# Scores of two graphs as four 32-row tiles in four PSUM banks, keys masked by two evacuations, and a new order of steps

### Which function is being tuned?

```python
q = split_heads(x @ Wq.T); k = split_heads(x @ Wk.T); v = split_heads(x @ Wv.T)
scores = einsum('bhqd,bhkd->bhqk', q, k) / sqrt(16) + log(adjacency + 1e-06)[:, None]
out = einsum('bhqk,bhkd->bhqd', softmax(scores, axis=-1), v)
x = layernorm(x + merge_heads(out) @ Wo.T)
```

### What does the change do?

The four banks `Q[0]` to `Q[3]` replace `S0`, `S1`, `M0` and `M1`. Scores are now made for two graphs in one step, by 16 matmuls in place of 4: 32 contraction rows (2 heads) and 256 columns each, one row tile per bank. Maximum, exponentials, transposes and adjacency products go bank by bank (2 heads of 2 graphs), interleaved in the order that `attention_steps` lists. The value, output and projection steps of the two graphs use the same four banks, so the second pair's scores wait for the first pair's `y2`. The 8 key DMAs per group are gone: two evacuations of the key matmul with a 0/1 scale per partition write the masked keys `km`, half as many columns as before. All four `MERGE` strings are new. Counters, names and the preparation follow. The core of the diff:

```diff
 def attention_steps(half):
     at = (1, half)
     out = [(*at, "te", 0), (*at, "x1_t", 0), (*at, "qkv", 0)]
-    for b in range(GB):
-        out += [(*at, "s", b), (*at, "max", b), (*at, "t", b), (*at, "p", b)]
-        if b == 2:
-            out += [(*at, "on", 0), (*at, "wo", 0)]
-        out += [(*at, "a", b)]
-        if b == 1:
-            out += [(*at, "u", 0)]
-    return out + [(*at, "u", 1), (*at, "on", 1), (*at, "wo", 1)]
+    for w in range(PAIRS):
+        out += [(*at, "s", w)]
+        for kind, j in (("max", 0), ("max", 1), ("t", 0), ("max", 2), ("t", 1), ("p", 0), ("max", 3), ("t", 2), ("p", 1),
+                        ("t", 3), ("p", 2), ("p", 3)):
+            out += [(*at, kind, BANKS * w + j)]
+        out += [(*at, kind, w) for kind in ("a", "u", "on", "wo")]
+    return out
...
-        SS = ctx.enter_context(nc.psum_tensor("SS", [P, 2 * 512], F32))
-        S0, S1 = SS[:, 0:512], SS[:, 512:1024]
-        M0, M1, M2, RT, RA, RB = (bank(n) for n in ("M0", "M1", "M2", "RT", "RA", "RB"))
+        Q = [bank(f"Q{j}") for j in range(BANKS)]
+        M2, RT, RA, RB = (bank(n) for n in ("M2", "RT", "RA", "RB"))
...
-            def spread_keys(g, it):
-                wait(sp, "k_t", it, g + 1)
-                for h in range(HEADS):
-                    r = slice(DH * h, DH * h + DH)
-                    sp.dma_start(km[g][r, :, h % HALF, :], kT[g][r, :, :]).then_inc(km_in[g], 16)
...
                     wait(act, "k_mm", it, g + 1)
-                    act.activation(cols(kT[g]), S0[:, :], ACT.Copy).then_inc(S["k_t"], 1)
+                    for i in range(2):
+                        act.activation(km[g][:, :, i, :], Q[1][:, :].rearrange("p (b k) -> p b k", b=GB), ACT.Copy,
+                                       scale=slot_p[:, i:i + 1]).then_inc(S["k_t"], 1)
                     wait(act, "q_mm", it, g + 1)
-                    act.activation(cols(qT[g]), S1[:, :], ACT.Copy).then_inc(S["q_t"], 1)
+                    act.activation(cols(qT[g]), Q[2][:, :], ACT.Copy).then_inc(S["q_t"], 1)
                 elif kind == "max":
-                    wait(act, "s_neg", it, n + 1)
-                    for h in range(HEADS):
-                        S_ = S0 if h < GB else S1
-                        ins = act.activation(e_s[:, h, :], S_[:, (h % GB) * P:(h % GB + 1) * P], ACT.Exp,
-                                             bias=s_ng[:, h:h + 1])
-                        if h % GB == GB - 1:
-                            ins.then_inc(S["e_act"], 1)
-                elif kind == "a" and k % 2:
-                    wait(act, "av_mm", it, n + 1)
-                    act.activation(o_ts[:, :, :, :].rearrange("p a h q -> p (a h q)"), M0[:, :], ACT.Copy).then_inc(S["o_t"], 1)
+                    wait(act, "s_neg", it, BANKS * PAIRS * g + k + 1)
+                    j = k % BANKS
+                    for c in range(4):
+                        ins = act.activation(e_s[:, j, c, :], Q[j][:, c * P:(c + 1) * P], ACT.Exp, bias=s_ng[:, j, c:c + 1])
+                    ins.then_inc(S["e_act"], 1)
...
+            after(dve.tensor_reduce(head_p[:, :], ident[:, :].rearrange("p (h r) -> p h r", h=HEADS), AX_X, ALU.add))
+            after(dve.tensor_reduce(slot_p[:, :], head_p[:, :].rearrange("p (a i) -> p i a", i=2), AX_X, ALU.add))
...
                 elif kind == "max":
-                    wait(dve, "s_mm", it, n + 1)
-                    dve.tensor_reduce(s_ng[:, :], SS[:, :].rearrange("p (h k) -> p h k", h=HEADS), AX_X, ALU.max, negate=True)\
+                    wait(dve, "s_mm", it, PAIRS * g + k // BANKS + 1)
+                    j = k % BANKS
+                    dve.tensor_reduce(s_ng[:, j, :], Q[j][:, :].rearrange("p (c k) -> p c k", c=4), AX_X, ALU.max, negate=True)\
                         .then_inc(S["s_neg"], 1)
                 elif kind == "p":
                     wait(dve, "adj_te", it, g + 1)
-                    for j, S_ in enumerate((S0, S1)):
-                        wait(dve, "et_mm", it, 2 * n + j + 1)
-                        dve.tensor_tensor(p_s[:, GB * j:GB * j + GB, :], S_[:, :].rearrange("p (h q) -> p h q", h=GB),
-                                          adjTe[g][:, k, :].unsqueeze(1).broadcast_to([P, GB, P]), ALU.mult).then_inc(S["p_t"], 1)
+                    wait(dve, "et_mm", it, BANKS * PAIRS * g + k + 1)
+                    w, j = k // BANKS, k % BANKS
+                    dve.tensor_tensor(p_s[:, j, :, :].rearrange("p (b h) q -> p b h q", b=2),
+                                      Q[j][:, :].rearrange("p (b h q) -> p b h q", b=2, h=2),
+                                      adjTe[g][:, 2 * w:2 * w + 2, :].unsqueeze(2).broadcast_to([P, 2, 2, P]), ALU.mult)\
+                        .then_inc(S["p_t"], 1)
                 elif kind == "u":
...
-                    wait_before(pe, "on_t", it, g)
+                    wait_before(pe, "o_t", it, g)
...
+                    wait_before(pe, "o_n", it, g)
+                    pe.matmul(Q[1][:, :], wT[:, WK, :], cols(xT[g]), start=True, stop=True).then_inc(S["k_mm"], 1)
+                    wait_before(pe, "on_t", it, g)
+                    pe.matmul(Q[2][:, :], wT[:, WQ, :], cols(xT[g]), start=True, stop=True).then_inc(S["q_mm"], 1)
...
                 elif kind == "s":
                     if k == 0:
-                        wait(pe, "k_t", it, g + 1)
+                        wait(pe, "k_t", it, 2 * g + 2)
                         wait(pe, "q_t", it, g + 1)
-                        pe.wait_ge(km_in[g], (it + 1) * (16 * HEADS))
+                        wait(pe, "v_p", it, g + 1)
                     else:
-                        wait(pe, "p_t", it, 2 * n)
-                    for j, S_ in enumerate((S0, S1)):
-                        r = slice(HALF * DH * j, HALF * DH * (j + 1))
-                        ins = pe.matmul(S_[:, :], qT[g][r, k, :], km[g][r, k, :, :].rearrange("p h k -> p (h k)"),
-                                        start=True, stop=True)
+                        wait(pe, "y2", it, PAIRS * g + k)
+                    for b in range(2):
+                        for j in range(BANKS):
+                            r = slice(2 * DH * j, 2 * DH * (j + 1))
+                            ins = pe.matmul(Q[j][:, 2 * P * b:2 * P * (b + 1)], qT[g][r, 2 * k + b, :],
+                                            km[g][r, 2 * k + b, :, :].rearrange("p h k -> p (h k)"), start=True, stop=True)
                     ins.then_inc(S["s_mm"], 1)
                 elif kind == "t":
-                    for j, S_ in enumerate((S0, S1)):
-                        wait(pe, "e_act", it, 2 * n + j + 1)
-                        for h in range(GB):
-                            ins = turn(S_[:, h * P:(h + 1) * P], e_s[:, GB * j + h, :])
-                        ins.then_inc(S["et_mm"], 1)
+                    wait(pe, "e_act", it, BANKS * PAIRS * g + k + 1)
+                    j = k % BANKS
+                    for c in range(4):
+                        ins = turn(Q[j][:, c * P:(c + 1) * P], e_s[:, j, c, :])
+                    ins.then_inc(S["et_mm"], 1)
...
+                    wait(pe, "p_t", it, BANKS * (PAIRS * g + k + 1))
+                    for b in range(2):
+                        for h in range(HEADS):
+                            c = b * 2 * P + (h // GB) * P
+                            r = NS * (h % GB)
+                            ins = pe.matmul(Q[0][r:r + NS, c:c + P], vp[g][:, 2 * k + b, h, :], p_s[:, h // 2, 2 * b + h % 2, :],
+                                            start=True, stop=True)
```

More of the change, by code:

```diff
@@ L28 @@
 SCALE = float(DH) ** -0.5
-HALF = HEADS // 2
+BANKS = 4
+PAIRS = GB // 2
 PER = dict(
@@ L34 @@
     ln1=3 * NG, ln1_pow=NG, ln2=3 * NG, ln2_pow=NG, ln3=3 * NG, ln3_pow=NG, x1=NG, x2=NG,
-    adjt_mm=NG, adj_t=NG, adj_te=NG, x1t_mm=NG, x1_t=NG, x1_b=NG, k_mm=NG, q_mm=NG, v_mm=NG, k_t=NG, q_t=NG, v_p=NG,
-    s_mm=GB * NG, s_neg=GB * NG, e_act=2 * GB * NG, et_mm=2 * GB * NG, p_t=2 * GB * NG,
-    av_mm=GB * NG, o_t=2 * NG, u_mm=2 * NG, den=2 * NG, o_n=2 * NG, ont_mm=2 * NG, on_t=2 * NG, wo_mm=2 * NG, y2=2 * NG,
+    adjt_mm=NG, adj_t=NG, adj_te=NG, x1t_mm=NG, x1_t=NG, x1_b=NG, k_mm=NG, q_mm=NG, v_mm=NG, k_t=2 * NG, q_t=NG, v_p=NG,
+    s_mm=PAIRS * NG, s_neg=BANKS * PAIRS * NG, e_act=BANKS * PAIRS * NG, et_mm=BANKS * PAIRS * NG, p_t=BANKS * PAIRS * NG,
+    av_mm=PAIRS * NG, o_t=PAIRS * NG, u_mm=PAIRS * NG, den=PAIRS * NG, o_n=PAIRS * NG, ont_mm=PAIRS * NG, on_t=PAIRS * NG,
+    wo_mm=PAIRS * NG, y2=PAIRS * NG,
     deg=3 * NG, deg_pow=NG, dinv=NG, x2t_mm=NG, x2_t=NG, t_mm=NG, t_b=NG, t_d=NG, a_mm=NG, a_relu=NG, y3=NG,
@@ L49 @@
 MERGE = dict(
[L50 to L57, removed]
+    tensor=("AARRABRRBRRABRARBRAARARRAAAAARAAARBARBRRARBARRRARARABRARRRBRAAABRAARARRRRARRABRAARRARBARRABRRA",
+            "AARBARRBRRAAARRRRAARARARBAARRAARARARARBRARRABRABRRAABRARAARRRRBARBRRBAARBRAARARARARRARAARRAR"),
+    vector=("RARRBAABRRBARRAARRABARAAAARAAARARRRBRRBAAARRBARRARAARAARBRRRRABRRAAAARRRABARRRARRRBARRAARRBRBA",
```

(110 more changed lines are left out.)

### What does the profiler show before the change?

How to read it: one execution, slowest core, us unless ns; L and a number is a source line. 1 busy time by engine, 2 the same in 40 slices (tenths; PEclk the granted TensorE clock), 3 DMA queues, 4 the chain that set the end, 5 groups by cost and what they waited for, 6 DMA issues and landing times.

```text
span 1932.0 us, 32634 instructions
## 1 busy us (share of the span) xinstructions
PE 1765.6 (91%) x11548; PEld 1354.2 (70%) x11548; DVE 1514.8 (78%) x3880; ACT 1172.8 (61%) x2738; POOL 736.1 (38%) x620
## 2 busy tenths in 40 slices
PE   4678999999999999999999999999999999999985
PEld 3345677777777777767777777767777777776663
DVE  3336689797978888797988889787988989788764
ACT  0233566767676666767666666757576666756552
POOL 1102244343434434443444344443434334333332
PEclk8568999999999999999999999999999999999997
DMA  2101000110101101110101011110111011010000
GB/s 68 31 12 26 23 19 24 32 28 18 42 18 32 28 17 27 30 30 18 42 17 32 16 28 29 29 31 17 32 29 25 19 32 29 18 28 17 12 6 11
DMA packets 105275, 49.26 MB, mean 25 GB/s; under 512 B 14725, under 2 KB 105114, under 8 KB 105114
## 3 DMA queue, kind: packets, MB, share of 16 engines
q1 hardware_dynamic: 105114, 47.18, 9.6%
HBM read 30.36 MB, written 8.39 MB: 20 GB/s over the span
## 4 chain that ended last, share of the span: by engine, by line
PE 73%; DVE 13%; ACT 5%; issue 3%; SPq 2%; DMA 1%; POOL 1%; POOLq 0%; DVEq 0%; ACTq 0%
PE RB L842 13%; PE RA L842 13%; PE RT L1015 8%; PE SS L936 7%; PE SS L811 5%; PE M L811 5%; PE RT L811 4%; PE M L954 4%; ACT e_s L520 2%; PE M L881 2%; PE M L875 2%; SPq L366 2%; DVE stats L616 2%; PE M L973 2%; DVE x L643 2%
## 5 line engine op out<-in xcount | busy, mean ns | idle before, releaser
L464 POOL TENSOR_TENSOR h_lo<-hT,h_hi 128x512 fp32r<-128x512 f32 x160 | 209.9, 1312 | 450.9 <-ACT h_hi L542 383.5
L520 ACT ACTIVATE e_s<-SS,s_ng 128x128 f32<-128x128 f32 x1024 | 277.3, 388 | 103.9 <-DVE s_ng L732 103.9
L432 POOL TENSOR_TENSOR rs<-ve,half_neg 128x4 f32<-128x4 f32 x128 | 155.6, 1215 | 351.2 <-DVE ve L621 351.2
L467 POOL TENSOR_TENSOR hd<-hT,nn 128x512 f32<-128x512 f32 x160 | 206.2, 1288 | 139.6 <-ACT nn L554 138.0
L554 ACT ACTIVATE nn<-tr,wT 128x512 f32<-128x512 f32 x160 | 117.0, 731 | 170.8 <-DVE tr L784 170.7
L776 DVE TENSOR_TENSOR agg_lo<-RT,agg_hi 128x512 fp32r<-128x512 f32 x160 | 110.2, 689 | 113.1 <-ACT agg_hi L545 110.8
L732 DVE TENSOR_REDUCE s_ng<-SS 128x8 f32<-128x1024 f32 x128 | 156.0, 1218 | 44.2 <-PE SS L936 44.2
L738 DVE TENSOR_TENSOR p_s<-SS,adjTe 128x512 f32<-128x512 f32 x256 | 165.2, 684 | 24.2 <-PE SS L811 22.4
L811 PE MATMUL SS<-ident,e_s 128*128 128x128 f32 x1024 | 145.9, 283 | 19.7 <-ACT e_s L520 19.7
L936 PE MATMUL SS<-km,qT 64*128 64x512 f32 x512 | 151.2, 668 | 13.6 <-DMA km<-kT 13.6
L780 DVE SCALAR_TENSOR_TENSOR un<-tr,un 128x512 f32<-128x512 f32 x160 | 118.5, 741 | 52.3 <-ACT un L551 52.3
(11 more groups left out here) (187 smaller groups left out, 4284.4 us busy)
## 6 DMA issues: line engine op xcount, KB each, us to landing
adjn<-in_adj_dram SPq DMA_DIRECT2D x32, 256.0 KB, 2.8
xin<-in_x_dram SPq DMA_DIRECT2D x32, 256.0 KB, 3.1
km<-kT SPq DMA_DIRECT2D x256, 32.0 KB, 2.0
adjr<-in_adj_dram SPq DMA_DIRECT2D x32, 256.0 KB, 3.0
out_dram<-x SPq DMA_DIRECT2D x32, 256.0 KB, 2.7
adjc<-in_adj_dram SPq DMA_DIRECT2D x128, 4.0 KB, 1.7
xs<-in_x_dram SPq DMA_DIRECT2D x128, 16.0 KB, 1.8
W1s<-in_L_gnn_W_dram SPq DMA_DIRECT2D x1, 640.0 KB
```

The costliest lines, as they stand in the source:

```text
L432: return pool.tensor_tensor(r[:, :], v[:, :], half_neg[:, 0, 0:GB], ALU.pow)
L464: pool.tensor_tensor(h_lo[g][:, :], hT[g][:, :], h_hi[g][:, :], ALU.subtract).then_inc(SG["h_lo"][g], 1)
L467: pool.tensor_tensor(hd[g][:, :], hT[g][:, :], nn[g][:, :], ALU.subtract).then_inc(SG["hd"][g], 1)
L520: ins = act.activation(e_s[:, h, :], S_[:, (h % GB) * P:(h % GB + 1) * P], ACT.Exp, bias=s_ng[:, h:h + 1])
```

### What were the times without the change?

| | before |
|---|---|
| time, median of 3 runs | 1930.01 us (1927.95 to 1930.7) |
| profiled execution, its own time | 1934.07 us |
| span of its trace | 1932.0 us |
| TensorE matmul (PE) busy | 1765.6 us (91%) |
| TensorE weight load (PEld) busy | 1354.2 us (70%) |
| VectorE (DVE) busy | 1514.8 us (78%) |
| ScalarE (ACT) busy | 1172.8 us (61%) |
| GpSimd (POOL) busy | 736.1 us (38%) |
| share of the chain of waits | PE 73%, DVE 13%, ACT 5%, issue 3% |
| DMA, mean over the span | 25 GB/s |

### What happened to the run time?

The edit saved 4.5% of the run time.

The kernel takes 1841.55 us, median of 4 runs (1841.17 to 1845.9), against 1929.62 us (1927.95 to 1930.7): the ratio is 0.9549, 95% interval [0.9533, 0.9566], 88 us less. The forecast was 1881 us, with a range down to 1842 us: the time lies at that lower end, 0.45 us under the figure, which is less than the runs differ among themselves.

The account below looks back on a forecast made before the run. TensorE was taken to bound the steady part. About 60 us of scores plus 13 us of key-DMA wait, less 24 us of new waits, gave about 49 us less: 1881 us, range 1842 to 1926 us.

Parts of the forecast that it names:

- 60 us of scores: TensorE's score matmuls: four row tiles overlap 3.2 times, like the column tiles, taking about 60 us off TensorE.
- 13 us of the DMA wait: TensorE's wait for the key DMAs, 13.6 us, goes.
- 24 us of new waits: Attention chain on one set of four banks: a third of the gain was expected back as TensorE waits.
- TensorE bounds the kernel, and VectorE is no bound yet: Steady part: TensorE busy 382.75 of 400 us before the change; VectorE stands near 87% after it.
- ScalarE gets 23 us more, VectorE under 10 for its maximum: ScalarE: 32 more evacuations of 0.72 us, 23 us; VectorE: maximum cut in two, under 10 us in all.
- 1.6 us idle per round of a pair: Serial banks idle TensorE in 64 attention rounds, 100 us, ending near 1957 us; chance of slower 0.12.
- no overlap beyond two tiles: Score matmuls: four row tiles overlap no better than two, scores save nothing, time stays near 1925 us.

### Why was the prediction right, and where it was short?

The main cause of the 88 us is less work on TensorE, which sets the time: its busy time fell from 1765.6 to 1650.0 us, 76.9 us of it in the scores (151.2 to 74.3) and 19.8 us in the value step (90.3 to 70.5), and its idle time rose by 23.0 us. In the new kernel this work counts in full: with the scores issued twice, the score group was busy 57.0 us more and the kernel took 57.5 us more (1899.05 us). In the old kernel it counts in the main: with half of the score columns left out, the score group was busy 58.1 us less, all of TensorE 37.9 us less, and the kernel took 37.5 us less. No run put the old value step or the old order back alone, so their shares are read from the profile and not shown by a run.

The forecast went the right way, by the right mechanism, but too short: 49 us less against 88. Its sum was 60 us of scores and 13 us of the DMA wait, less 24 us of new waits. In the two traces it is 115.6 us of TensorE work and 13.6 us of the DMA wait, less 36.6 us of new waits, 92.6 us of the span. Both the work and the waits were forecast too small; the two errors in part cancel, and that the time still met the edge of the range is partly luck.

- *TensorE bounds the kernel, and VectorE is no bound yet.* Right: 376.54 of 400 us busy in the steady part after, VectorE 349.92.
- *The scores shrink by about 60 us, as four row tiles overlap 3.2 times (0.66 us a graph, at best 0.53).* Right in kind and too small; it was 76.9 us, to 0.58 us a graph. (From the 1.18 us a graph that the forecast started with, 0.66 us would have given 67 us; 60 follows from the steady 1.13 us.) The factor was read off the column tiles of the value step, whose records include what each step costs at its ends. Twice the scores in one step showed the columns alone: 0.054 us a record of 256 columns, against 0.86/4 = 0.215 us for half of a full-array record (two of 512 columns take 0.86 us), 4.0 times. The rest of a step, 1.07 us from its start to the next step's less 0.86, is 0.21 us, and the change pays it once for two graphs; before it was 0.20 us for each. So the sum is columns 128 x 0.43 = 55 us and ends 64 x 0.2 = 13 us. Of the 9 us missing to 76.9, some 5 lie in the first 200 us: 11 graphs took 18.7 us there before, 12 took 7.8 us after, where at the steady 1.13 and 1.15 us a step it would be 12.4 and 6.9. (The granted clock was 0.69 and 0.75 in the two halves of this stretch before, 0.70 and 0.93 after.) The other 3 to 4 us are the last records of a step, which overlap the next step's and count as busy in both.
- *The sum had no term for the value step.* This is the step that failed: 32 records in one step (1.08 us) replace two steps of 16 (0.64 us each). That gives 64 x 0.20 = 13 us with no fewer records; the rest of the 19.8 us is read as the steps that waited for the products half by half (one took 0.81 us) and the slow start. With the scores it makes 97 us in place of 60, most of the way from 1881 to 1841.55 us; the sum also had nothing for the 16.3 us that the groups now overlap more.
- *A third of the gain comes back as TensorE waits, 24 us.* Too small: the idle time rose by 23.0 us in all, but that is after the 13.6 us of the DMA wait went, so the new waits are 36.6 us. The reason given was that the four banks are shared, so that the second pair's scores wait for the first pair's result. Of that very wait there are 10.0 us. The waits for the normalised output (30.8 to 48.0 us) and for the products (1.0 to 16.6) stand in the same chain and may come from it too; those for `x` and `hT` (20.6 us more) belong to the gated layers. No run separates them.
- *The 13.6 us wait for the key DMAs goes.* It did, but this priced the DMAs in the old order. With them put back into the new kernel TensorE waited 88.4 us for them and the kernel took 1965.24 us, slower than before: the way over the DMAs takes some 8.6 us from the key matmul to the scores, and the new order leaves 5.7 where the old one left 8.8. The masks are not a 13.6 us item but a condition of the new order. Likewise the order itself: with the maxima, transposes and products of a pair grouped by kind it took 1909.22 us, and with one order for all engines 2269.94 us; in each of these the other orders stayed as tuned for the new kernel. The old order could not be tried on the new steps, so how much the new one gained over it stays open.
- *ScalarE gets 23 us more, VectorE under 10 for its maximum.* ScalarE was 18.0 us more busy. VectorE's maximum was 11.8 us more, a little over the forecast, its total 6.0 us less.
- *The ways to a slower kernel*, 1.6 us idle per round of a pair and no overlap beyond two tiles, did not occur: 36.6/64 = 0.57 us of new waits per round, and the 4.0 above.

The Trainium skill, "TensorEngine Tiling (Array Packing)", Theoretical Speedup, gives up to 4 times for a contraction of 32 rows or fewer; the trace agrees for the columns (4.0). The same page of the Trainium skill, Key Properties, says that changing the tiling mode drains TensorE; the 0.21 us at the ends of a step fits that, but no run here separates a change of mode from the other costs of a step's ends.

### What carries over to other kernels?

When one engine is full, price a change by that engine's busy time: added score work came back in full here (57.0 us as 57.5), removed score work in the old kernel by two thirds (58.1 us as 37.5). Small tiled matmuls have a part per step beside their columns, so put more of them into one step, and look for that gain in neighbouring steps that the change merges as well. Add up waits gross: a net change of the idle time hides a wait that went beside larger ones that came (23.0 us net, 36.6 new). A wait's present size prices its removal only in the present order; in a tighter order the same DMA hop cost 88.4 us of waits in place of 13.6, and 123.7 us of time, so a part that looks cheap may be what the rest stands on.

### What did the runs show of the hardware?

- Four row tiles of 32 rows in four banks ran float32 columns 4.0 times as fast as the full array (0.054 us for each record added to a step, against 0.215 us for as many columns of a full-array record), and it made no difference whether neighbouring matmuls were on different tiles or two in a row on the same one (1.15 and 1.17 us for 16 records).
- Two row tiles of 64 rows ran them twice as fast: four records of 512 columns took 1.06 us from start to start and four of 256 took 0.63 us, so that 1024 columns cost 0.43 us, as long as 512 take on the full array (0.86 us for two records).
- A new wait on TensorE can cost more than its own length. With the key DMAs back, a wait of 2.74 us was followed by 4 us at a granted clock of 0.61; over the span the clock was 0.936 against 0.957, and the same instructions, group by group, summed to 42.9 us more. With one order for all engines (490 us idle) the clock was 0.912 and the sum 106 us more.
- Busy time can grow without any instruction taking longer. With the steps of a pair grouped by kind TensorE was busy 34 us more, while the sum of its groups rose by 1.7 us: the records overlapped less.
